# Decays ahead of the tiles at the change of batch, and a reordered last step, in a fused state-space layer

## The diff under test

The change has three parts.

- Slot 56, the change of batch. The load of the second batch's input is made in four pieces, each with a semaphore of its own, and the projection waits for one piece at a time. ScalarE does the exponentials of the next slot (`decays`), all four row splits of the output weights, and the split of one weight tile before it takes results out of the projection. GpSimd makes `xdtd` (`decayed`) first, VectorE does all four row splits before the convolution, and TensorE does the output projection before the sum of squares.
- Last step. The rows of `sign` are loaded in two parts, three of them a slot earlier into the free weight buffer; ScalarE makes the high parts in slots 121 and 122, and GpSimd instead of VectorE makes the low parts. For blocks 0 to 5 ScalarE instead of VectorE subtracts the mean; the factor 1/sigma is no longer applied to the tokens but, multiplied with the scale by GpSimd, to the finished product.
- Blocks 6 and 7. Block 6 is turned between the two halves of the last output projection and multiplied in slot 129. Block 7 is multiplied and added in two halves of 256 columns, high passes first, and stored in two halves.

```diff
-        sign_raw, fn = gate[LAST_FREE][:, 0:KT], gate[LAST_FREE][:, KT:KT + 2]
+        sign_last, fn = gate[LAST_FREE][:, 0], gate[LAST_FREE][:, KT:KT + 2]
+        sign_raw = [wraw[:, kt] for kt in range(RING)] + [sign_last]
 
         def sign_part(ring, tokens, kt):
             return ring[:, kt] if kt < RING else tokens[:, 0:2, 2 * P:4 * P]
 
-        def sign_rows(t, kt):
-            return t[:, kt] if kt < RING else t[:, kt].rearrange("p (a c) -> p a c", a=2)
+        def sign_rows(kt):
+            return sign_raw[kt] if kt < RING else sign_raw[kt].rearrange("p (a c) -> p a c", a=2)
...
         LAST = NSLOT - SLOTS
         FFN_NORM = [LAST + 1 + f for f in range(B * U - 2)] + [NSLOT, NSLOT + 1]
-        FFN_TURN = [q + 1 for q in FFN_NORM]
-        FFN_MUL = [min(q + 2, NSLOT + 2) for q in FFN_NORM]
         END = NSLOT + 2
-
-        def feed_forward(sl, norm, turn, mul):
+        LATE = B * U - 2
+        FFN_TURN = [q + 1 for q in FFN_NORM[:LATE]] + [NSLOT, END]
+        FFN_MUL = [q + 2 for q in FFN_NORM[:LATE]] + [NSLOT + 1, END]
+        FFN_ADD = FFN_MUL[:LATE] + [END, END]
...
                 if sl.q0 == (G - 1) * SLOTS:
 
                     sp.wait_ge(proj_mm, PT * G)
-                    sp.dma_start(flat(hThi[:, :, :]).bitcast(F32), hT_d[0]).then_inc(hT_ld, 16)
-                    sp.dma_start(flat(hTlo[:, :, :]).bitcast(F32), hT_d[1]).then_inc(hT_ld, 16)
+                    for kt in range(KT):
+                        cols = slice(kt * T, (kt + 1) * T)
+                        sp.dma_start(hThi[:, kt].bitcast(F32), hT_d[0][:, cols]).then_inc(hT_ld[kt], 16)
+                        sp.dma_start(hTlo[:, kt].bitcast(F32), hT_d[1][:, cols]).then_inc(hT_ld[kt], 16)
...
+                if sl.q0 == LAST:
+
+                    sp.wait_ge(w_lo, PT * STEPS)
+                    sp.dma_start(wraw[:, 0:RING], sign_d[0:RING * P].rearrange("(k p) o -> p k o", p=P)).then_inc(sign_ld, 16)
                 if sl.q0 == LAST + 1:
 
                     sp.wait_ge(y_gated, START + LAST)
-                    sp.dma_start(sign_raw, sign_d.rearrange("(k p) o -> p k o", p=P)).then_inc(sign_ld, 16)
+                    sp.dma_start(sign_last, sign_d[RING * P:KT * P]).then_inc(last_ld, 16)
...
-            for n in range(B * U):
+            for n in range(B * U - 1):
                 sp.wait_ge(ffn_up, n + 1)
                 sp.dma_start(out_d[n // U, (n % U) * P:(n % U + 1) * P, :], acc[:, n // U, n % U]).then_inc(out_st, 16)
-            sp.wait_ge(out_st, 16 * B * U)
+            for half in range(2):
+                cols = slice(half * H // 2, (half + 1) * H // 2)
+                sp.wait_ge(ffn_up, B * U + half)
+                sp.dma_start(out_d[B - 1, (U - 1) * P:T, cols], acc[:, B - 1, U - 1, cols]).then_inc(out_st, 16)
+            sp.wait_ge(out_st, 16 * (B * U + 1))
...
+            def input_loaded(kt):
+                pe.wait_ge(hT_ld[kt], 32)
+
             def project(sl, tiles):
-                if sl.q0 == (G - 1) * SLOTS:
-                    pe.wait_ge(hT_ld, 32)
...
-                           input_ready if sl.q0 == -SLOTS and j == 0 else None).then_inc(proj_mm, 1)
-
-            def out_project(sl):
+                           {-SLOTS: input_ready, (G - 1) * SLOTS: input_loaded}.get(sl.q0) if j == 0 else None
+                           ).then_inc(proj_mm, 1)
...
+                def half_done(j):
+                    if j == HT // 2:
+                        between(sl)
+
                 last = split3(out_ps[:], lambda j: yhi[:, j], lambda j: ylo[:, j], lambda j: ohi[:, hf * HT + j],
-                              lambda j: olo[:, hf * HT + j], HT, hf == 0, hf == 1)
+                              lambda j: olo[:, hf * HT + j], HT, hf == 0, hf == 1, half_done if between else None)
...
+            def multiply_last(f):
+
+                tok = fn_tokens(f)
+                for half in range(2):
+                    cols = slice(half * H // 2, (half + 1) * H // 2)
+                    out = (y_ps, st_ps)[half][:, cols]
+                    rows = [(sign_part(whi, hThi, kt)[:, half] if kt == RING else whi[:, kt, cols],
+                             sign_part(wlo, hTlo, kt)[:, half] if kt == RING else wlo[:, kt, cols]) for kt in range(KT)]
+                    pe.wait_ge(ffn_hi, f + 1)
+                    for kt in range(KT):
+                        for i in range(2):
+                            pe.matmul(out, hThi[:, kt, tok], rows[kt][i], start=kt == 0 and i == 0, stop=False)
+                    pe.wait_ge(ffn_lo, f + 1)
+                    for kt in range(KT):
+                        last = pe.matmul(out, hTlo[:, kt, tok], rows[kt][0], start=False, stop=kt == KT - 1)
+                    last.then_inc(ffn_mm, 1)
...
-                    for stage in (out_project, sum_squares) if sl.q0 >= LAST else (sum_squares, out_project):
-                        if stage is out_project or sl.k % 2 == 0:
-                            stage(sl.at(-1))
+                    if sl.q0 == NSLOT:
+                        def between(done):
+                            sum_squares(done)
+                            turn(LATE)
+                        out_project(sl.at(-1), between)
+                    else:
+                        for stage in (out_project, sum_squares) if input_late or sl.q0 >= LAST else (sum_squares, out_project):
+                            if stage is out_project or sl.k % 2 == 0:
+                                stage(sl.at(-1))
...
-            feed_forward(Slot(END), None, turn, multiply)
+            turn(B * U - 1)
+            multiply_last(B * U - 1)
...
+            def centre(f):
+                n, u = f // U, f % U
+                act.wait_ge(ffn_nmean, f + 1)
+                if f >= 2:
+                    act.wait_ge(ffn_tr, f - 1)
+                act.activation(fn[:, f % 2], acc[:, n, u], ACT.Identity, bias=nmr[:, u]).then_inc(centred_s, 1)
...
+                input_late = sl.q0 == (G - 1) * SLOTS
                 decays_first = 0 < sl.k < SLOTS - 1
                 if sl.next and decays_first:
                     chunk_decays(sl.at(1))
...
                     gated(sl.at(-1))
                 if sl.next and not decays_first:
                     chunk_decays(sl.at(1))
-                feed_forward(sl, None, turn, None)
+                feed_forward(sl, turn=turn)
+                if input_late:
+                    decays(sl.at(1))
                 if sl.cur and sl.q0 >= SLOTS and sl.k < 2:
-                    split_o(sl, range(sl.k * HT, sl.k * HT + 2))
-                early = min(1, len(now)) if sl.k < X_SILU_SLOT and sl.next and sl.q0 >= 0 else 0
+                    split_o(sl, range(sl.k * HT, sl.k * HT + (HT if input_late else 2)))
+                if input_late:
+                    split_w(sl.at(1), then[:1])
+                early = min(1, len(now)) if sl.k < X_SILU_SLOT and sl.next and sl.q0 >= 0 and not input_late else 0
                 if early:
                     leave_projection(sl, now[0])
-                if sl.next and not decays_first:
+                if sl.next and not decays_first and not input_late:
                     decays(sl.at(1))
                 for i in range(RING):
                     for j in now[max(i, early):i + 1]:
                         leave_projection(sl, j)
-                    split_w(sl.at(1), then[max(i, w_first):i + 1])
+                    split_w(sl.at(1), then[max(i, 1 if input_late else w_first):i + 1])
                     if i == 1 and sl.proj and sl.k == X_SILU_SLOT:
                         silu_x(sl)
-                if sl.cur and sl.q0 >= SLOTS and sl.k < 2:
+                if sl.cur and sl.q0 >= SLOTS and sl.k < 2 and not input_late:
                     split_o(sl, range(sl.k * HT + 2, (sl.k + 1) * HT))
                 if sl.proj and sl.k == SLOTS - 1:
                     silu_gate(sl)
                 split_o(Slot(0), FIRST_O_SPLIT.get(sl.q0, ()))
+                if sl.q0 == LAST + 1:
+                    split_sign(range(RING))
                 if sl.q0 == LAST + 2:
-                    split_sign()
+                    split_sign(range(RING, KT))
+                feed_forward(sl, norm=only(range(LATE), centre))
...
+                input_late = sl.q0 == (G - 1) * SLOTS
+                if input_late:
+                    decayed(sl)
                 if sl.next:
                     mask_inputs(sl.at(1))
                 if sl.cur:
...
                     mask(sl.at(1))
                 if sl.older and sl.k % 2 == 1:
                     group_root(sl.at(-2))
-                if sl.cur and leaves(sl):
+                if sl.cur and leaves(sl) and not input_late:
                     decayed(sl)
                 if sl.prev:
                     squares(sl.at(-1))
-                feed_forward(sl, ffn_norm_root, None, None)
+                feed_forward(sl, norm=ffn_scale)
+                if sl.q0 == LAST + 1:
+                    split_sign(range(2))
+                if sl.q0 == LAST + 2:
```

(123 more changed lines are left out.)

2 lines of the change are left out of this document (added).

## What the kernel has to compute

```python
# x: (2, 512, 512); in_proj_w: (18560, 512); 128 heads of 64, 8 groups of 16 heads, state size 128
x = x + attn(layernorm(x))          # Mamba2: projection, 4-tap convolution, chunked scan, gated group norm, out projection
x = x + einsum("bsi,io->bso", layernorm(x), sign) * softplus(scale)     # sign: 512 x 512 of +1 and -1

def attn(h):
    gate, xBC, dt = split(h @ in_proj_w.T, [8192, 8192 + 10240])
    x, B, C = split(silu(causal_conv4(xBC) + conv_b), ...)
    dt = clip(softplus(dt + dt_bias), 0.001, 100)
    cs = cumsum(dt * A) within each chunk of 128 tokens
    Y = ((C B^T) * exp(cs_l - cs_s), lower triangle) @ (x * dt) + exp(cs) * (C @ state) + D * x
    state = exp(cs_end) * state + B^T @ (exp(cs_end - cs) * x * dt)
    y = Y * silu(gate)
    return (y * rsqrt(mean of y^2 over each group of 1024 + eps) * norm_w) @ out_proj_w.T
```

## The kernel as it stood

| | |
|---|---|
| time, median of 3 runs | 1675.24 us (1673.08 to 1677.93) |
| the profiled execution: its time, its span | 1673.64 us, 1671.9 us |
| TensorE busy | 1615.2 us (97%) |
| VectorE busy | 1378.9 us (82%) |
| ScalarE busy | 1174.4 us (70%) |
| GpSimd busy | 1040.2 us (62%) |
| low part of a weight tile on GpSimd (L781) | 1295 ns |
| high part of a weight tile on ScalarE (L624) | 622 ns |
| load of one row of output weights (oraw) | 2.7 us from issue to landing |
| add of the last block (L992), start and length | 1668.66 us, 0.75 us |

### Its profile

The page is one execution under the profiler, slowest core; times in us unless marked ns, Lnnn a source line. Parts: engine busy times, 40 slices in busy tenths (PEclk is TensorE's granted clock), DMA queues, the critical chain, the costliest instruction groups (busy, mean ns, idle before and its releaser), DMA issues.

```text
span 1671.9 us, 28685 instructions
## 1 busy us (share of the span) xinstructions
PE 1615.2 (97%) x9812; PEld 1284.8 (77%) x9812; DVE 1378.9 (82%) x1973; ACT 1174.4 (70%) x2339; POOL 1040.2 (62%) x1039
## 2 busy tenths in 40 slices
PE   6989999999999999998999999999999999999888
PEld 5768778787787878787787877878778787877676
DVE  6789696978969698894978969697896969889696
ACT  4676867678686776866677686767868677686752
POOL 2366675766667576674766667576676757667452
PEclk9999999999999999999999999999999999999999
DMA  3842333433333233333433333243333324343221
GB/s 119 212 133 89 118 119 98 137 106 114 114 110 124 94 130 106 127 114 122 133 104 124 104 117 120 96 140 104 114 114 110 123 95 131 101 131 108 76 102 38
DMA packets 104718, 191.08 MB, mean 114 GB/s; under 512 B 28544, under 2 KB 31744, under 8 KB 104064
## 3 DMA queue, kind: packets, MB, share of 16 engines
q1 hardware_dynamic: 104576, 189.26, 34.9%
HBM read 183.45 MB, written 5.77 MB: 113 GB/s over the span
## 4 chain that ended last, share of the span: by engine, by line
PE 67%; DVE 13%; ACT 11%; issue 5%; POOL 2%; DMA 1%; SPq 1%; DVEq 0%; ACTq 0%; POOLq 0%
PE proj_ps L409 33%; PE out_ps L409 17%; PE y_ps L532 5%; DVE olo L1052 5%; PE y_ps L537 4%; ACT seg L701 4%; PE st_ps L545 3%; PE xT_ps L508 2%; ACT ohi L714 1%; DVE xs L1006 1%; PE xT_ps L495 1%; ACT ysq L682 1%; ACT whi L624 1%; DVE cdec L1081 1%; ACT L692 1%
## 5 line engine op out<-in xcount | busy, mean ns | idle before, releaser
L781 POOL TENSOR_TENSOR wlo<-wraw,whi 128x512 fp32r<-128x512 f32 x288 | 368.0, 1295 | 213.0 <-ACT whi L624 213.0
L409 PE MATMUL proj_ps<-hThi,whi 128*128 128x512 f32 x1152 | 464.0, 403 | 10.9 <-POOL wlo L781 5.3
L409 PE MATMUL proj_ps<-hThi,wlo 128*128 128x512 f32 x1152 | 451.5, 392 | 0.0
L409 PE MATMUL proj_ps<-hTlo,whi 128*128 128x512 f32 x1152 | 450.1, 391 | 0.0
L701 ACT ACTIVATE seg<-seg,dtcs 128x128 f32<-128x128 f32 x1024 | 312.5, 388 | 90.6 <-POOL seg L813 90.6
L841 POOL TENSOR_TENSOR sq<-ysq 128x256 f32<-128x256 f32 x128 | 115.4, 901 | 324.3 <-ACT ysq L682 324.3
L1006 DVE SCALAR_TENSOR_TENSOR xs<-proj_ps,par,xs 128x511 f32<-128x511 f32 (+2 forms) x384 | 286.2, 746 | 25.8 <-ACT xs L651 16.7
L409 PEld LDWEIGHTS proj_ps<-hThi,whi 128*128 128x128 f32 x1152 | 217.5, 189 | 55.0 <-issue 7.2
L409 PEld LDWEIGHTS proj_ps<-hThi,wlo 128*128 128x128 f32 x1152 | 217.0, 188 | 47.4
L409 PEld LDWEIGHTS proj_ps<-hTlo,whi 128*128 128x128 f32 x1152 | 217.7, 189 | 42.9 <-issue 0.9
L409 PE MATMUL out_ps<-ohi,yhi 128*128 128x512 f32 x512 | 228.1, 446 | 0.4 <-DVE acc L1109 0.4
(11 more groups left out here) (149 smaller groups left out, 2826.7 us busy)
## 6 DMA issues: line engine op xcount, KB each, us to landing
wraw<-in_w SPq DMA_DIRECT2D x288, 256.0 KB, 2.9
csb<-cs_scratch SPq DMA_DIRECT2D x128, 512.0 KB, 4.2
oraw<-in_ow SPq DMA_DIRECT2D x128, 256.0 KB, 2.7
out<-acc SPq DMA_DIRECT2D x8, 256.0 KB, 2.0
acc<-in_x SPq DMA_DIRECT2D x4, 256.0 KB, 3.7
acc<-in_x SPq DMA_DIRECT2D x1, 1024.0 KB, 7.8
hT_scratch<-ohi SPq DMA_DIRECT2D x1, 1024.0 KB, 5.0
hT_scratch<-olo SPq DMA_DIRECT2D x1, 1024.0 KB, 7.3
```

The costliest lines, as they stand in the source:

```text
L409: last = pe.matmul(out, a(kt), m(kt), start=start and kt == 0 and i == 0, stop=stop and kt == n_k - 1 and i == 2)
L781: pool.tensor_tensor(wlo[:, j % RING], wraw[:, j % RING], whi[:, j % RING].bitcast(F32), ALU.subtract).then_inc(w_lo, 1)
```

## A guess before measuring

The prediction took TensorE, busy for 97% of the span, as the bound, so only its stalls could be won. It summed 1675.2 - 4.5 - 0 - 6 = 1664.7 us and said 1664.5 us, range 1659 to 1669.5 us.

## On the chip

Faster: a run takes 0.51% less time than it did.

| | before | after |
|---|---|---|
| time, median of 6 runs | 1674.61 us (1672.22 to 1677.93) | 1666.36 us (1665.47 to 1667.23) |
| the profiled execution: its time, its span | 1673.64 us, 1671.9 us | 1666.83 us, 1665.0 us |
| TensorE, VectorE, ScalarE, GpSimd busy | 1615.2, 1378.9, 1174.4, 1040.2 us | 1612.9, 1375.6, 1178.6, 1048.1 us |

The ratio is 0.9949, 95% interval 0.9936 to 0.9962: the change makes the kernel 0.5% faster, 8.25 us by the medians. The two profiled spans differ by 6.9 us, and the interval (6.4 to 10.7 us) holds both.

A forecast was written before the change was run, and what follows sets the result against it.

The forecast's parts named there:

- Change of batch: Slot 56: waits for xdtd and xdt go, next weight tile's first matmul at about 791 us instead of 795.3; 4.5 us saved.
- Sign and centring work in the last step: Blocks 1 and 2 of the last step: sign subtractions move from VectorE to GpSimd; counted zero, between 2 us lost and 1 won.
- both mechanisms: Last step: GpSimd subtractions, some 1.3 us each, delay work behind them; three ScalarE copies lengthen the 3.92 us wait by about 1.
- a shorter wait for the last subtraction: Last step: the 1.25 us wait for the last sign subtraction shrinks, set against the losses there.
- The closing stages: End: block 6 turned inside the last output projection; last add near 1663.3 us instead of 1669.4, 6 us saved.
- its five terms: After the last output projection: block 6's product 2.8 us, turn 0.45, ScalarE 0.6, block 7's product in halves 2.8, add 0.45.

## Looking back

### Why the prediction was right or wrong

The kernel took 1666.36 us; the prediction was 1664.5 us, range 1659 to 1669.5 us, faster. The measured time lies in the range, and the direction is right. The predicted gain of 10.7 us was too large: 8.25 us by the medians, 6.9 us by the profiled spans; the range, 10.5 us wide, took in a term missed by 3.4 us. **The gain comes from two places, about 5 us at the change of batch where ScalarE's exponentials of slot 57 start 4.99 us earlier, and about 5.7 us in the closing stages, most of it from a product of block 6 that no longer stands behind an idle gap; the sign and centring work of the last step gives back 3.4 us, and that is the term that was missed.**

- *Change of batch, 4.5 us predicted.* Measured: 4.95 us (806.30 to 801.35 us between the scan of slot 55 and slot 120's sum of squares). The events came as forecast: the products of the next batch started at 782.5 us (782 predicted), the wait for the weight tile stayed, behind ScalarE's row splits and their load (ScalarE idled 3.95 us for it), and the tile's first matmul came at 791.27 us (about 791 predicted, against 795.3 before: 4.3 us apart, put as 4.5). But the forecast took that matmul for the limit, and it isn't. With TensorE's and GpSimd's old order put back TensorE didn't wait for the tile at all, and the stretch was still 802.18 us. In eight kernels the stretch goes with the start of ScalarE's exponentials of slot 57 (27.59 us behind slot 55's scan before, 22.60 us after); from there all take 778.71 to 778.78 us. In the changed kernel these exponentials wait for GpSimd's mask, which stands behind the tile's low part in GpSimd's list; so the tile's time gave nearly the right size, in part by luck. With the order of all engines put back and the four-piece load kept, the stretch was 806.36 us: the pieces alone bring nothing, and whether the order needs them was not run. The prediction gave the saving to GpSimd's and TensorE's order alone. With only these in place the stretch was 802.19 us; with only ScalarE's and VectorE's, 802.18 us. Either brings 4.1 us, both 4.95. With either alone the exponentials start 23.4 to 23.5 us behind the scan; what holds them there rather than at 22.6 was not taken apart.
- *Sign and centring work in the last step, counted as zero between 2 us lost and 1 us won.* **This is the step that failed.** Measured: 2.68 us lost up to the first sign product (25.76 to 28.44 us) and 0.7 us behind it, more than the bound of 2 us. The prediction named both mechanisms, that GpSimd's subtractions delay the mask, the exponentials and the output projection behind them, and that three ScalarE copies stand ahead of the first centring, but it let a shorter wait for the last subtraction cancel them. That wait grew, from 1.25 to 1.66 us. With only the low parts back on VectorE the kernel was shorter by 0.70 us up to the first sign product and 0.73 us behind it: 1.4 us is GpSimd's, whose mask kept ScalarE's exponentials waiting 2.49 us. With ScalarE's copies back in slot 122 too it was 1.35 us shorter again. These sizes rest on one trace of each kernel, and kernels with the same code differ by up to 0.6 us ahead of the first sign product; in the timed runs the differences don't show (ratios 0.9949, 0.9945 and 0.9944). The 0.63 us that then remain against the kernel before (26.39 against 25.76 us) are about as large as that spread and not explained: ScalarE's centring, VectorE's extra negation of the mean and the earlier load all stayed in that kernel, and none was run alone.
- *GpSimd as a place for subtractions.* One took 1.25 to 1.28 us there, and on VectorE 0.68 us (the fourth) and 0.95 us (2.84 us for three). The Trainium skill, "GPSIMD Engine Reference", section "Engine selection", puts two-input elementwise work on VectorE, with GpSimd about twice as slow. By that rule, the trace agrees for the fourth (1.25 against 0.68 us), and less for the other three (1.28 against 0.95 us). But the price of one instruction is the smaller part: what lost time is that two of them stood ahead of the mask.
- *The closing stages, 6 us predicted.* From the first sign product to the end: 67.84 us before, 62.89 after, with 0.73 us of the GpSimd loss in it, so 5.7 us won. With block 6 alone put back late the stretch was 67.40 us, so its move brings 4.5 us, mainly the 3.0 us gap and 1.3 us of slow matmuls (4.28 us for the 12 instead of 3.02). The other 1.2 us are what is left for block 7's halves and its hidden low part; they were not run alone. The length forecast from the end of the output projection to the last add was 7.2 us (its five terms add up to 7.1), and it took 7.85 us (1655.04 to 1662.89): block 6's product took 3.02 us and block 7's, in halves, 3.15 us where 2.8 was put for each, though block 7's product in the kernel before already took 3.02 us at full clock.
- *The clock.* The kernel before ran block 6's product after an idle gap of 3.01 us: the granted clock was 0.64 on average between 1659.2 and 1664.0 us, between the two levels of 1.2 and 2.4 GHz (0.5 and 1), and the 12 matmuls took 4.57 us. In the changed kernel it was 1.00 over the same product, which took 3.02 us. The prediction says nothing of the clock; it counted this gain in by taking the gap and the 4.57 us out of the tail and putting 2.8 us in their place.

### What to carry to other kernels

When two reorderings are made in one place, test each alone before both are credited, and look for the instruction whose start moves with the time: here each half brought 4.1 us and both together 4.95, and it was ScalarE's exponentials, not the weight tile that TensorE was seen to wait for. Work that is moved to an idler engine is priced by what then stands behind it in that engine's queue, not by the engine's busy share: GpSimd was 62% busy before the change, and two subtractions of 1.28 us ahead of its mask still held the exponentials for 2.49 us and, behind them, the output projection for 0.59 us. At the end of a kernel, look for a product whose operand could be ready before the last long run of matmuls ends, and put its transpose inside that run: here this filled a 3.0 us gap, and the product ran at granted clock 1.00 instead of 0.64.

### What the runs showed of the hardware

A stretch at half clock can cost nothing. The changed kernel and the one with block 6 late have the same code up to slot 128, and the first product of slot 57 waited for its tile about equally long in both (2.90 and 2.71 us). Windows of the changed kernel (from:to and length in us, then busy time of TensorE, its weight loads, VectorE, ScalarE and GpSimd, then granted clock, DMA share, GB/s), then of the other:

```profile
791.27:794.17 2.90, 2.90 (x13) 2.31 (x13) 2.87 (x7) 1.33 (x3) 2.65 (x3) 1.00 0.90 315
```

```profile
791.38:795.67 4.29, 4.29 (x12) 3.26 (x13) 4.22 (x9) 1.98 (x5) 3.99 (x4) 0.64 0.81 290
```

The same 12 matmuls took 2.90 us at clock 1.00 and 4.29 us at 0.64. By the next sum of squares the difference is gone:

```profile
813.20 0.49 PE L530 MATMUL xT_ps<-const,sqs 128*128 128x128 f32 x2 [1.62 <-POOL sqs L925]
```

```profile
813.35 0.49 PE L530 MATMUL xT_ps<-const,sqs 128*128 128x128 f32 x2
```

The faster one waits 1.62 us there for GpSimd, the slower one doesn't wait, and from slot 55's scan they are at 40.88 and 40.60 us. ScalarE's exponentials of slot 57, whose start the stretch follows, started at 22.60 and 22.33 us. So in these traces clock lost ahead of a wait on another engine is paid out of the wait, and clock lost in the tail, as for block 6, is paid in full. The Trainium skill, "TensorE: Matmul & The Clock Gate", section "What's actually happening", says that the point where the clock changes differs from run to run of one kernel. By that rule, the trace agrees: behind a wait of 2.71 us for the same tile the clock fell to 0.64 in the kernel with block 6 late and stayed at 1.00 in the kernel with all sign work back in slot 122, which has the same code up to there.

VectorE took longer over the same instructions while GpSimd was at work. In the changed kernel its copy of 128x8 took 1.01 us at 1591.33 us, beside a GpSimd instruction, and 0.16 us in the kernel with the low parts on VectorE, where GpSimd was idle; the 128x1024 product behind it took 2.06 and 1.23 us. VectorE then waited 1.96 us for ScalarE all the same, so no run shows that this cost time.
